# A new order of work in a two-layer transformer kernel: score pairs, value products and weight loads placed anew

**Profile.** How to read it: one execution, slowest core, us unless ns; L and a number is a source line. 1 busy time by engine, 2 the same in 40 slices (tenths; PEclk the granted TensorE clock), 3 DMA queues, 4 the chain that set the end, 5 groups by cost and what they waited for, 6 DMA issues and landing times. The chain is left out here.

```text
span 1828.3 us, 37441 instructions
## 1 busy us (share of the span) xinstructions
PE 1774.2 (97%) x12163; PEld 1456.9 (80%) x12163; DVE 1382.5 (76%) x4920; ACT 1112.8 (61%) x3292; POOL 1332.6 (73%) x1117
## 2 busy tenths in 40 slices
PE   8989999999999999999999999999999999999888
PEld 5868888878888878888888888888888788877666
DVE  3233988887777878778778877877877778889993
ACT  1345867665666657566665756666575665667542
POOL 0434899868777787868778686878868777887871
PEclk9999999999999999999999999999999999999999
DMA  9020000000000000000000000000000000000000
GB/s 325 9 89 16 1 15 11 15 4 25 13 18 13 17 20 7 21 13 22 13 18 19 7 21 13 22 13 13 24 7 19 13 22 10 10 16 19 7 13 15
DMA packets 38923, 44.20 MB, mean 24 GB/s; under 512 B 4851, under 2 KB 35353, under 8 KB 38217
## 3 DMA queue, kind: packets, MB, share of 16 engines
q1 hardware_dynamic: 34198, 37.54, 6.8%
q10 hardware_dynamic: 4531, 4.25, 0.8%
HBM read 37.48 MB, written 4.29 MB: 23 GB/s over the span
## 5 line engine op out<-in xcount | busy, mean ns | idle before, releaser
L935 POOL TENSOR_SCALAR work<-work 128x512 f32<-128x512 f32 x256 | 390.4, 1525 | 81.3 <-DVE work L1437 80.8
L1487 PE MATMUL bank<-work,w 128*128 128x256 f32 x1792 | 407.6, 381 | 0.0
L939 POOL TENSOR_TENSOR work<-work 128x512 f32<-128x512 f32 x256 | 327.6, 1280 | 100.0 <-ACT work L1170 82.5
L1487 PEld LDWEIGHTS bank<-work,w 128*128 128x128 f32 x1792 | 336.0, 191 | 44.9 <-issue 1.9
L1487 PE MATMUL bank<-work 128*32 128x128 f32 (+5 forms) x4308 | 288.8, 341 | 8.9 <-DVE work L1471 1.9
L1487 PE MATMUL bank<-work,wm 128*128 128x256 f32 x1072 | 253.0, 382 | 7.2 <-DVE work L1471 4.0
L1170 ACT ACTIVATE work<-bank,nmc 128x256 f32<-128x256 f32 x512 | 217.6, 489 | 44.5 <-DVE work L1430 36.8
L1487 PEld LDWEIGHTS bank<-work 128*32 128x32 f32 (+2 forms) x4308 | 174.1, 130 | 78.7 <-issue 55.3
L1422 DVE MAX8 work<-bank 128x8 f32<-128x256 f32 x512 | 191.2, 414 | 53.0 <-PE bank L1487 53.0
L1659 PE MATMUL bank<-ident,work 128*128 128x128 f32 x1536 | 224.3, 277 | 5.6 <-ACT work L1176 1.4
L1659 PEld LDWEIGHTS bank<-ident,work 128*128 128x128 f32 x1536 | 181.5, 142 | 56.8 <-issue 24.1
(11 more groups left out here) (164 smaller groups left out, 2856.7 us busy)
## 6 DMA issues: line engine op xcount, KB each, us to landing
bias_row<-gate_rows SPq DMA_DIRECT2D x48, 128.0 KB, 2.9
gate_row<-gate_rows SPq DMA_DIRECT2D x48, 128.0 KB, 2.9
ctx_in<-in_ctx_dram ACTq DMA_DIRECT2D x16, 256.0 KB, 2.7
work<-in_L_xcond_e_w_dram SPq DMA_DIRECT2D x6, 512.0 KB, 6.8
w<-in_L_xcond_e_w_dram SPq DMA_DIRECT2D x6, 512.0 KB, 8.4
work<-in_L_xcond_w_ada_dram SPq DMA_DIRECT2D x1, 2304.0 KB, 9.7
res<-in_x_dram SPq DMA_DIRECT2D x16, 128.0 KB, 2.2
res<-in_x_dram SPq DMA_DIRECT2D x32, 64.0 KB, 2.4
```

Of the source, the lines that this page charges most:

```text
L935: g.tensor_scalar(s2[:, k % 2, :], s2[:, k % 2, :], 0.5 * REPLACED, None, ALU.is_le).then_inc(mask_ready.sem, 1)
L939: g.tensor_tensor(e, e, s2[:, k % 2, :], ALU.mult).then_inc(p2_ready.sem, 1)
L1487: return nc.tensor.matmul(out_, lhsT, rhs, start=(k == 0), stop=(k == n - 1))
```

**Old kernel.**

- median of 3 runs: 1826.44 us (1825.24 to 1827.59)
- profiled execution: 1830.09 us, span 1828.3 us
- mean granted TensorE clock: 0.992
- TensorE (PE) busy: 1774.2 us, 97%
- TensorE weight load (PEld) busy: 1456.9 us, 80%
- VectorE (DVE) busy: 1382.5 us, 76%
- ScalarE (ACT) busy: 1112.8 us, 61%
- GpSimd (POOL) busy: 1332.6 us, 73%

**Task.**

```python
# layer 0: evidence attention, router, 3 experts, gate
nx = layer_norm(x);  k, v = ctx @ Wk, ctx @ Wv
evidence = softmax((nx @ Wq) @ k.T / 16) @ v
combined = concat([nx, evidence, cond])
probs = softmax(combined @ router_W + router_b)
routed = sum_e probs[e] * (silu(combined @ e_w1[e] + e_b1[e]) @ e_w2[e] + e_b2[e])
x = x + sigmoid(silu(combined @ gate_w1 + b) @ gate_w2 + b) * (routed @ out_w + out_b)
# layer 1: modulation by ada; windowed self-attention, top-16 cross-attention, SwiGLU MLP
h = ln(x) * (1 + sc) + sh
x = x + g * (self_attn(h, windows of 128, 16 heads of 16) @ w_so + b_so)
h = ln(x) * (1 + sc) + sh
s = (q @ k.T) / 4                      # 16 heads, 256 x 256 each
top_s, top_i = top_k(s, 16)
x = x + g * ((softmax(top_s) @ v[top_i]) @ w_co + b_co)
h = ln(x) * (1 + sc) + sh
x = x + g * ((silu(h @ w_a) * (h @ w_b)) @ w_m2 + b_m2)
```

**Modification.** The lists of all engines are replaced. In the steady order of TensorE each self pair (S1_g) follows directly behind a cross pair (S2_1 S1_0, S2_2 S1_1, S2_3 S1_2, S2_4 S1_3), and PV1_0 and PV2_0 follow directly behind S1_3 and S1_2. The opening and the closing are laid out anew in the same manner. The context of item 1 is loaded at the start, into the room of x of item 4, and x of item 4 is loaded once evT of item 1 has read it. The MLP weights are loaded in six pieces of 512 KB instead of two of 2 MB and 1 MB.

```diff
 PE_ORDER = [
-    "PT@2 T2_11@-1 M2@-2 M3@-2 hT2@0 k2@0 evT@2 q2@0",
-    "T2_12@-1 lgT@2 PV2_2@-1 M4@-2 H0@2 T2_13@-1 S2_0@0 S2_1@0 hT1@1",
-    "M5@-2 lg@2 H1@2",
-    "T2_14@-1 M6@-2 T2_15@-1 q1@1 k1@1 H2@2 M7@-2 S1_0@1 T2_0@0 v1@1 PV2_3@-1",
-    "v2@0 S1_1@1 S2_2@0 T2_1@0 T1_0@1 H3@2 co@-1 T1_1@1 T2_2@0",
-    "Y0@2 T1_2@1 T2_3@0 S1_2@1 S2_3@0 T1_3@1 ctxT@3 T2_4@0",
-    "PV2_0@0",
-    "H6@2 ym0@-2 T1_4@1 PV1_0@1 T2_5@0 S1_3@1 S2_4@0",
-    "T1_5@1 ym1@-2 Y1@2",
-    "T1_6@1 T2_6@0",
-    "H4@2",
-    "T1_7@1 hT3@-1 S2_5@0 S2_6@0",
-    "kp@3 PV1_1@1 H5@2 T2_7@0",
-    "so@1 PV2_1@0 nxT@3 T2_8@0 g@2 sc@3",
-    "T2_9@0 M0@-1",
-    "Y2@2 T2_10@0 M1@-1 S2_7@0",
+    "k2@0 T2_11@-1 S2_7@-1 q2@0 H0@2 S2_0@0",
+    "PV2_2@-1 T2_12@-1 hT1@1 H1@2 T2_13@-1 M5@-2 T2_14@-1 k1@1 M6@-2",
+    "T2_15@-1 q1@1 v1@1 S2_1@0 S1_0@1 lgT@2 PV2_3@-1 T2_0@0 v2@0 M7@-2",
+    "H2@2 T2_1@0 lg@2 S2_2@0 S1_1@1 T2_2@0",
+    "T1_0@1 co@-1",
+    "H3@2 ym0@-2 T1_1@1",
+    "Y0@2 T2_3@0",
+    "T1_2@1 S2_3@0 S1_2@1",
+    "PV2_0@0 ctxT@3 H6@2 T1_3@1 ym1@-2 T2_4@0 H4@2",
+    "T2_5@0 T1_4@1 S2_4@0 S1_3@1 PV1_0@1 T2_6@0 Y1@2",
+    "T1_5@1 H5@2 kp@3 T2_7@0 T1_6@1 T1_7@1",
+    "S2_5@0 S2_6@0 nxT@3 g@2 PV1_1@1 hT3@-1 PV2_1@0 T2_8@0",
+    "sc@3 so@1 Y2@2 T2_9@0",
+    "PT@3 M0@-1 M1@-1",
+    "M2@-1 T2_10@0",
+    "evT@3 hT2@1 M3@-1 M4@-1",
 ]
...
+        ctx1_loaded = load_signal("second_ctx")
...
+        def ctx_room(b):
+            return res[:, 4, :, :] if b == 1 else ctx_in[:, :, :]
...
-            ("x", 2), ("x", 3), ("x", 4),
+            ("x", 2), ("x", 3),
...
-                if name == "mlp":
+                if name == "mlp0":
                     sp.wait_ge(setup_mm, max(written(n)[1] for n in SETUP if n[0:5] == "w_w2_" or n == "w_wqk"))
-                    sp.dma_start(wm1[:, :, :], rows(w_m1)).then_inc(wm1_loaded, 16)
-                    sp.dma_start(wm2[:, :, :], rows(w_m2)).then_inc(wm2_loaded, 16)
+                if name[0:3] == "mlp" and int(name[3]) < 4:
+                    lo = int(name[3]) * HID // 2
+                    sp.dma_start(wm1[:, :, lo:lo + HID // 2], rows(w_m1[:, lo:lo + HID // 2])).then_inc(wm1_loaded, 16)
+                if name[0:3] == "mlp" and int(name[3]) >= 4:
+                    lo = (int(name[3]) - 4) * HID // P // 2
+                    sp.dma_start(wm2[:, lo:lo + HID // P // 2, :], rows(w_m2[lo * P:lo * P + HID // 2, :])).then_inc(wm2_loaded, 16)
...
-                if name == "x" and b >= 5:
+                if name == "x" and b == 4:
+                    sp.wait_ge(dense_written, dense.at("evT", 1))
+                if name == "x" and b >= 4:
                     load_x(b)
...
             load_ctx(0)
+            load_ctx(1)
...
-                    if b + 1 < B:
+                    if b == 0:
+                        load_ctx(2)
+                    if 1 < b < B - 1:
                         load_ctx(b + 1)
...
                 if name == "ctxT":
-                    pe.wait_ge(ctx_loaded.sem, ctx_loaded.at(b))
-                    last = transpose4(bank, ctx_in)
+                    if b == 1:
+                        pe.wait_ge(ctx1_loaded, 16)
+                    else:
+                        pe.wait_ge(ctx_loaded.sem, ctx_loaded.at(max(b - 1, 0)))
+                    last = transpose4(bank, ctx_room(b))
...
-                        pe.wait_ge(wm1_loaded, 16)
+                        pe.wait_ge(wm1_loaded, 16 * 4)
...
-                        pe.wait_ge(wm2_loaded, 16)
+                        pe.wait_ge(wm2_loaded, 16 * 2)
```

The end of TensorE's closing list:

```diff
-    "M6@14 T2_15@15 M7@14 PV2_3@15 co@15 ym0@14 ym1@14 hT3@15 M0@15 M1@15 M2@15 M3@15",
-    "M4@15 M5@15 M6@15 M7@15 ym0@15 ym1@15",
+    "M5@14 M6@14 T2_13@15 M7@14 T2_14@15 T2_15@15 PV2_3@15 co@15 ym0@14 ym1@14 hT3@15 M0@15",
+    "M1@15 M2@15 M3@15 M4@15 M5@15 M6@15 M7@15 ym0@15 ym1@15",
```

More of the change, by code:

```diff
@@ L49 @@
+    "S2_5@0 S2_6@0 nxT@3 g@2 PV1_1@1 hT3@-1 PV2_1@0 T2_8@0",
[3 more added lines that the diff above has]
+    "evT@3 hT2@1 M3@-1 M4@-1",
 ]
 ACT_ORDER = [
[L51 to L66, removed]
+    "e2_13@-1 M4@-2 k2@0 q2@0 t2_11@-1 H0@2 e2_14@-1",
+    "R2_2@-1",
+    "t2_12@-1 hT1@1 e2_15@-1 H1@2",
@@ new lines @@
+    "t2_13@-1 x16_3@-1 e2_0@0 M5@-2 t2_14@-1",
+    "k1@1 t2_15@-1 M6@-2 e2_1@0 q1@1 lgT@2 t2_0@0",
+    "e2_2@0 R2_3@-1 e1_0@1 e2_3@0 M7@-2 e1_1@1 H2@2",
+    "t2_1@0 e2_4@0 x16_0@0 lg@2 t2_2@0",
+    "e1_2@1 t1_0@1 H3@2 e2_5@0 e1_3@1 t1_1@1",
+    "t2_3@0 ctxT@3 e2_6@0 R2_0@0 t1_2@1",
+    "e1_4@1 H6@2 e1_5@1 t1_3@1 e2_7@0 t2_4@0 t2_5@0 x16_1@0 H4@2 e1_6@1 R1_0@1 e2_8@0",
+    "t1_4@1 t1_5@1 e1_7@1 t2_6@0 e2_9@0 H5@2 kp@3",
+    "t1_6@1 t2_7@0 t1_7@1 nxT@3",
+    "e2_10@0 R1_1@1 hT3@-1 e2_11@0 g@2",
@@ L67 @@
+    "R2_1@0 t2_8@0 sc@3 PT@3 x16_2@0 M0@-1",
+    "t2_9@0 M1@-1 M2@-1 t2_10@0 hT2@1 e2_12@0",
+    "evT@3 M3@-1",
 ]
 DVE_ORDER = [
[L69 to L84, removed]
+    "top0@0 r2b_3@-1 M5@-2",
+    "top1@0 M6@-2 v1@1",
+    "top2@0 m1_0@1 m1_1@1 O2_3@-1",
+    "top3@0 v2@0 r2a_0@0 M7@-2 lg@2",
+    "top4@0 m1_2@1 r2b_0@0 m1_3@1",
+    "co@-1 top5@0 pr@2 st3@-1 ym0@-2 mix@2",
+    "Y0@2 top6@0 m1_4@1 r1_0@1 O2_0@0 m1_5@1",
+    "top7@0 r2a_1@0 ym1@-2 m1_6@1",
+    "top8@0 m1_7@1 O1_0@1 r2b_1@0 st0@3",
@@ L85 @@
+    "top9@0 r1_1@1",
+    "Y1@2 top10@0 zg@2 O1_1@1",
+    "top11@0 O2_1@0 nm@3 so@1 r2a_2@0 st2@1",
+    "p0@3 Y2@2 top12@0 M0@-1 M1@-1 r2b_2@0",
+    "M2@-1 top13@0 x1@2 M3@-1 st1@2",
+    "M4@-1 top14@0",
+    "top15@0 O2_2@0 r2a_3@0",
 ]
 POOL_ORDER = [
[L87 to L93, removed]
-    "",
[L95 to L102, removed]
+    "mk1@0 H1@2 mk2@0",
+    "gw2@-1 mk3@0 mk4@0",
+    "rp2_0@0 H2@2",
+    "mk5@0",
+    "nrm3@-1 mk6@0 H3@2 gw1@1 rp1_0@1",
+    "H6@2 mk7@0 H4@2",
+    "nrm0@3",
+    "mk8@0 rp1_1@1",
+    "rp2_1@0 mk9@0",
+    "H5@2 mk10@0",
+    "mk11@0 nrm2@1 mk12@0",
+    "mk13@0 rp2_2@0",
+    "nrm1@2 mk14@0 mk15@0",
+    "mk0@1",
+    "H0@3 rp2_3@0",
+    "",
 ]
 SP_ORDER = [
+    "bias3@1",
     "",
@@ L109 @@
     "",
-    "gate2@2",
     "",
-    "",
-    "store@0 gate3@1 bias2@3",
+    "bias2@3",
+    "store@0 gate3@1 gate2@2",
     "x@5",
@@ L117 @@
     "",
+    "",
     "bias1@4",
-    "bias3@2",
     "",
@@ L992, in load_ctx @@
             def load_ctx(b):
-                act.dma_start(ctx_in[:, :, :], ctx_1024[b, :, :].rearrange("(t p) c -> p t c", p=P)).then_inc(ctx_loaded.sem, 16)
+                src = ctx_1024[b, :, :].rearrange("(t p) c -> p t c", p=P)
+                if b == 1:
+                    act.dma_start(ctx_room(b), src).then_inc(ctx1_loaded, 16)
+                else:
+                    act.dma_start(ctx_room(b), src).then_inc(ctx_loaded.sem, 16)
             for dst, src in vector_loads:
@@ L1679, in _ @@
                     pe.wait_ge(pT0_ready.sem, pT0_ready.at(b))
-                    last = by_channel(bank, ctx_in, 0, pT0)
+                    last = by_channel(bank, ctx_room(b), 0, pT0)
                 if name == "lgT":
```

**Estimate beforehand.** TensorE was taken to bound the kernel (busy 1465.08 of 1478 us in the middle). The terms gave 1826.4 - 7.6 - 4 - 1 = 1813.8 us; with 2 us kept for new waits, 1816 us, range 1808 to 1824.

**Outcome.** Faster: a run takes 0.56% less time than it did.

The kernel after takes 1816.31 us (median of 6 runs, 1815.30 to 1819.42), the one before in the same runs 1826.99 us. The ratio is 0.9944, 95% interval 0.9931 to 0.9957: 0.6% faster, 10.7 us.

The account below looks back on a forecast made before the run.

Parts of the forecast that it names:

- the steady order: TensorE's repeated order in the middle: fewer entries into narrow work save 0.3 us per item, 4 us over 14 items.
- The opening: Kernel start: item 1's context loaded first and MLP load in six pieces remove a wait and lower-clock stretch, 7.6 us.
- the pairing of self and cross scores: Steady order: putting self and cross pairs together saves nothing, as both orders have seven score groups per item.
- The joins: Steady order: value products directly behind scores and lgT behind S1_0 each spare one entry into narrow work, 0.3 us per item.
- The closing: End of the kernel: M7@14 moved ahead of the last transposes into idle time, about 1 us.
- The way to the other side: Middle: S2_0 alone and S2_1 late delay VectorE's top-16, 1 us per item in 16 items, 1830 us; slower 0.07.

**Why the prediction was right in its time and wrong in its terms.**

**The time.** 1816 us with a range of 1808 to 1824 us was forecast, and 1816.31 us was measured. That the number fits so well is luck: it rests on two errors that cancel. The opening was to bring 7.6 us and lost some 5 us, and the steady order was to bring 4 us and brought 10.6 us in seven items alone, some 14 us in the whole middle (estimates from the number of matmuls done in each window of the two traces).

**The main cause** is the steady order: an item in the middle takes 105.8 instead of 107.3 us of TensorE, which is the bounding engine (busy 1469.53 of 1478 us there). 0.6 of the 1.5 us are stretches of narrow work (scores, value products, router logits, which use 32 rows or 32 columns of TensorE at a time) that now touch: 13 stretches per item became 9, and each costs 0.15 us to enter and leave. That price was measured: with one wide transpose put between scores and value product at 42 places of the kernel after, and nothing moved, each place cost 0.26 us where the transpose alone costs 0.11 us, an item took 106.6 us, and the kernel 1825.8 us. In the whole program 207 stretches became 168, 39 x 0.15 = 6 us. The page of the Trainium skill on tiling ("TensorEngine Tiling (Array Packing)", Key Properties) says that a change of the tiling mode drains TensorE; the trace agrees between wide and narrow work, by 0.15 us for both ways together. From row-tiled scores to column-tiled value products, also a change of mode, it shows nothing added: 2.09 us together, 1.07 and 1.02 us apart.

**The other 0.9 us per item** are two short waits of TensorE that the layout as a whole no longer has. Before, one expert product waited 0.41 us per item for the bank that ScalarE was still reading, which cost 0.7 us from start to start, and a score group started 0.2 us late; between 800 and 1300 us the kernel after waits for nothing. Which step of the layout did this is not isolated, and may not be one: with the waiting product alone put one step earlier in the kernel before, its wait went and another of 1.04 us came, an item took 107.9 us, and the time was 1831.4 us, no better. With only the score groups of the kernel before moved beside value products, the stretches fell to 164, and the kernel took 1864.3 us; with scores and value products of the kernel after exchanged, 1859.9 us. In the first of these runs the scores came 0.45 to 2.3 us later, in the second the scores came about 1 us later and the value products 1 us earlier, and in both TensorE waited for ScalarE and VectorE in every item.

**That the pairing of self and cross scores saves nothing by itself** was right as far as the traces tell: both kernels have 118 score groups, a lone pair fills 1.06 us and a joined one 1.08 us, and the change only trades which pair stands alone.

**The joins** were forecast as three per item at 0.11 us, 0.3 us; they are four at 0.15 us. The step that failed there is that only the entry was priced (right, 0.10 us) and not the exit (0.05 us), and that one join was not seen: a lone cross pair (S2_0) at the end of one line of the list stands directly ahead of the value product (PV2_2) that begins the next. The waits that the new order takes away, 0.9 us per item and the larger part of the gain, were not in the sum at all.

**The opening** was forecast as 7.6 us won. The mechanism is real: with the loads alone changed, the wait of 5.59 us and the slow stretch behind it went, the router product of item 1 came 8.9 us earlier (7.8 us of it at this place), 7.9 us still held at item 12, and the kernel was 4.9 us faster. The step that failed is that only TensorE's list and the loads were looked at. VectorE's new opening has the statistics of x of item 1 as its fourth step, where they stood behind most of the weight steps before; VectorE waits there 14.18 us for x, and TensorE 10.79 us for the conditioning behind it. TensorE's idle time in the first 182 us rose from 15.7 to 21.7 us. With this one step moved back the kernel took 1806.0 us, 10.3 us less than the kernel after by the medians and 14 us by the ratios to the kernel before.

**The closing** was to bring 1 us by an MLP product moved ahead. No such gain can be read off: TensorE's idle time is 25 us in both. The two traces differ there by some 7 us for the work done, but the granted clock is 0.98 instead of 0.94, and the traced execution of the kernel before was a long one (1830.09 us). How much of this belongs to the layout was not tested.

**The way to the other side** (late scores feed VectorE's top-16 late and new waits eat the gain, 1830 us) did not come, but the danger is real: with the scores of the kernel before moved 0.45 to 2.3 us later the kernel took 1864.3 us, 33 us more, and an item 2.6 us more. That VectorE's top-16 is the link was not shown; ScalarE ended the longest of these waits.

**What to carry to other kernels.**

When static lists are laid out anew, look through the opening of every engine for a step that waits for a load: in a list that is walked in order, one early step that needs a late transfer holds all the steps behind it. Here such a step stood on VectorE, which is not the bottleneck, and cost the kernel 10 us or more. On a full TensorE put row-tiled and column-tiled work in one stretch, but only where no step has to leave its place for it by much; 0.15 us per join is little beside the 2.6 and 2.8 us per item that moves of 0.45 to 2.3 us brought. A wait that TensorE shows in a tight pipeline is not a gain to be had until its removal is seen in the period of an item; and where it does go, the period can win more than the idle time shown (0.7 us for a wait of 0.41 us).

**What the runs showed of the hardware.**

A score group takes the same time from start to start whether it has 4, 8, 12 or 16 instructions in up to four row quadrants: 1.06 to 1.09 us. Between a row-tiled group and a column-tiled one no time is added (2.09 us together, 1.07 and 1.02 us apart), while a change from wide to narrow work and back adds 0.15 us (0.10 us on the way in, 0.05 us on the way out).
